# Two states of a state-space scan in one GpSimd multiply

### What does this kernel compute?

```python
def step(state, inp):
    x_t, dt_t, k_t, q_t = inp
    dtv = jax.nn.sigmoid(dt_t + dt_head_b)
    dtv = dtv / (1.0 + dtv * jnp.sum(k_t * k_t, axis=-1, keepdims=True))
    kk = k_t * k_t
    state = state * (1.0 - dtv[..., None] * kk[:, None, :]) + (x_t * dtv)[..., None] * k_t[:, None, :]
    y_t = jnp.einsum('bdn,bn->bd', state, q_t)
    return (state, y_t)
```

### What was edited?

POOL's input and read-out each work on two neighbouring states in one operation of 128x2048 elements, with one operation of each kind per eight places. A read-out of a pair waits for the scans of both states and for all sums of the pair before it; an input of a pair waits until both states that lay in its half of `st` are read out and saved. TensorE does the four sums of a pair in four places in a row, and none in the next four. The first sum stands at place 28 instead of 22, the first read-out at 27 instead of 23, and the back stage (`yz`, `yt`, `yT`, `out`, `x_scan`) and the opening of `pY` move by about four places. Buffers keep their sizes.

```diff
-    xs0=45, ..., yz0=19, yz1=19, yt0=21, yT0=20, yt1=22, yT1=22, out=25, x_scan=28, ln_d=40,
-    rows_d=42, turn_d=74, mod_d=75, score=79, scores=81, dec=11, sum=22, open0=21, open1=24, dec_t=6, saved=21,
-    scan=13, rd=23, inp=14)
+    xs0=45, ..., yz0=23, yz1=24, yt0=25, yT0=25, yt1=26, yT1=26, out=29, x_scan=31, ln_d=40,
+    rows_d=42, turn_d=74, mod_d=75, score=79, scores=81, dec=11, sum=28, open0=25, open1=26, dec_t=6, saved=21,
+    scan=13, rd=27, inp=14)
...
-            piece = nth(n, "sum", 2)
-            if 0 <= piece < 2 * DS:
-                m, t = piece // 2, piece % 2
-                if t == 0:
-                    pe.wait_ge(sem("read_out"), it * DS + m + 1)
+            after_pair = n - AT["sum"]
+            if 0 <= after_pair < 4 * DS and after_pair % 8 < 4:
+                m, t = after_pair // 8 * 2 + after_pair % 4 // 2, after_pair % 2
+                if m % 2 == 0 and t == 0:
+                    pe.wait_ge(sem("read_out"), it * DS + m + 2)
...
-            m = nth(n, "rd", 4)
-            if 0 <= m < DS:
-                pool.wait_ge(sem("scanned"), it * DT * DS + DT * m + DT)
-                pool.wait_ge(sem("summed"), it * 2 * DS + 2 * m - 2)
-                pool.tensor_tensor(sq[:, m % 2], st[:, m % 4], kqb[:, m % SLOTS, 1, :].unsqueeze(1).broadcast_to([P, DT, TB]),
-                                   ALU.mult).then_inc(sem("read_out"), 1)
-            m = nth(n, "inp", 4)
-            if 0 <= m < DS:
+            p = nth(n, "rd", 8)
+            if 0 <= p < DS // 2:
+                m = 2 * p
+                pool.wait_ge(sem("scanned"), it * DT * DS + DT * m + 2 * DT)
+                pool.wait_ge(sem("summed"), it * 2 * DS + 2 * m)
+                pool.tensor_tensor(sq[:, :], st[:, m % 4:m % 4 + 2],
+                                   kqb[:, m % SLOTS:m % SLOTS + 2, 1, :].unsqueeze(2).broadcast_to([P, 2, DT, TB]),
+                                   ALU.mult).then_inc(sem("read_out"), 2)
+            p = nth(n, "inp", 8)
+            if 0 <= p < DS // 2:
+                m = 2 * p
...
-                pool.wait_ge(sem("saved"), it * DS + m - 3)
-                pool.wait_ge(sem("read_out"), it * DS + m - 3)
-                pool.sem_inc(sem("st_free"), 1)
-                pool.tensor_tensor(st[:, m % 4], turn2(u, it, DT * TB).rearrange("p (k t) -> p k t", k=DT),
-                                   kqb[:, m % SLOTS, 0, :].unsqueeze(1).broadcast_to([P, DT, TB]), ALU.mult)\
-                    .then_inc(sem("inp"), 1)
+                pool.wait_ge(sem("saved"), it * DS + m - 2)
+                pool.wait_ge(sem("read_out"), it * DS + m - 2)
+                pool.tensor_tensor(st[:, m % 4:m % 4 + 2],
+                                   turn2(u, it, DT * TB).rearrange("p (k t) -> p k t", k=DT).unsqueeze(1)
+                                   .broadcast_to([P, 2, DT, TB]),
+                                   kqb[:, m % SLOTS:m % SLOTS + 2, 0, :].unsqueeze(2).broadcast_to([P, 2, DT, TB]), ALU.mult)\
+                    .then_inc(sem("inp"), 2)
```

More of the change, by code:

```diff
@@ L64 @@
     xs0=45, xs1=46, inz0=50, sz0=46, dkq_mm=50, dkq=52, inz1=51, sz1=52, kturn=53, kk=53, dt0=53, dt1=55, sig0=54,
-    sig1=56, den=57, nd=60, ut=61, u=69, yz0=19, yz1=19, yt0=21, yT0=20, yt1=22, yT1=22, out=25, x_scan=28, ln_d=40,
-    rows_d=42, turn_d=74, mod_d=75, score=79, scores=81, dec=11, sum=22, open0=21, open1=24, dec_t=6, saved=21,
-    scan=13, rd=23, inp=14)
+    sig1=56, den=57, nd=60, ut=61, u=69, yz0=23, yz1=24, yt0=25, yT0=25, yt1=26, yT1=26, out=29, x_scan=31, ln_d=40,
+    rows_d=42, turn_d=74, mod_d=75, score=79, scores=81, dec=11, sum=28, open0=25, open1=26, dec_t=6, saved=21,
+    scan=13, rd=27, inp=14)
 PER_BLOCK = dict(
@@ L1183, in scan_pool @@
         def scan_pool(pool, it, n):
-            m = nth(n, "rd", 4)
-            if 0 <= m < DS:
-                pool.wait_ge(sem("scanned"), it * DT * DS + DT * m + DT)
-                pool.wait_ge(sem("summed"), it * 2 * DS + 2 * m - 2)
-                pool.tensor_tensor(sq[:, m % 2], st[:, m % 4], kqb[:, m % SLOTS, 1, :].unsqueeze(1).broadcast_to([P, DT, TB]),
-                                   ALU.mult).then_inc(sem("read_out"), 1)
-            m = nth(n, "inp", 4)
-            if 0 <= m < DS:
+            p = nth(n, "rd", 8)
[9 more added lines that the diff above has]
+                m = 2 * p
                 pool.wait_ge(sem(f"kq_in{m % SLOTS // 2}"), it * (DS // SLOTS * 16) + (m // SLOTS + 1) * 16)
-                if m == 0:
+                if p == 0:
                     pool.wait_ge(sem("u"), it * 2 + 2)
-                pool.wait_ge(sem("saved"), it * DS + m - 3)
-                pool.wait_ge(sem("read_out"), it * DS + m - 3)
-                pool.sem_inc(sem("st_free"), 1)
-                pool.tensor_tensor(st[:, m % 4], turn2(u, it, DT * TB).rearrange("p (k t) -> p k t", k=DT),
-                                   kqb[:, m % SLOTS, 0, :].unsqueeze(1).broadcast_to([P, DT, TB]), ALU.mult)\
-                    .then_inc(sem("inp"), 1)
+                pool.wait_ge(sem("saved"), it * DS + m - 2)
[5 more added lines that the diff above has]
+                    .then_inc(sem("inp"), 2)
         def back_pe(pe, it, n, front):
```

### What does the profiler show before the change?

The page is one execution under the profiler, slowest core; times in us unless marked ns, Lnnn a source line. Parts: engine busy times, 40 slices in busy tenths (PEclk is TensorE's granted clock), DMA queues, the critical chain, the costliest instruction groups (busy, mean ns, idle before and its releaser), DMA issues.

```text
span 1858.7 us, 34159 instructions
## 1 busy us (share of the span) xinstructions
PE 1720.0 (93%) x12348; PEld 1482.7 (80%) x12348; DVE 1474.0 (79%) x3116; ACT 1379.3 (74%) x2705; POOL 1369.9 (74%) x644
## 2 busy tenths in 40 slices
PE   6788999999999999999999999998776999999998
PEld 5567788887878888887878888787665888899997
DVE  3547888888888888888988888898899678766663
ACT  3468879888887988888798888878643756566664
POOL 0008899898989989898998989898999234444443
PEclk9899999999999999999999999999998999999999
DMA  5011122112122212212221221222122434555552
GB/s 195 1 46 52 64 69 70 61 66 81 50 84 74 70 55 72 81 46 87 75 68 54 75 81 41 92 69 75 57 70 91 136 97 115 136 137 134 136 134 29
DMA packets 69463, 149.86 MB, mean 81 GB/s; under 512 B 5936, under 2 KB 43312, under 8 KB 68912
## 3 DMA queue, kind: packets, MB, share of 16 engines
q1 hardware_dynamic: 57008, 130.90, 20.6%
q0 software_dynamic: 12288, 16.79, 5.2%
HBM read 121.98 MB, written 17.30 MB: 75 GB/s over the span
## 4 chain that ended last, share of the span: by engine, by line
PE 77%; POOL 7%; issue 7%; DVE 5%; ACT 4%; DMA 0%; POOLq 0%; DVEq 0%; ACTq 0%
PE po L1832 9%; PE pD L1130 9%; PE ph L1832 9%; PE pY L1147 9%; PE pA L729 6%; POOL room L1188 3%; PE pA L631 3%; POOL room L1198 3%; PE pB L926 3%; PE pB L936 3%; PE pB L1226 3%; DVE room L1179 2%; PE pA L657 2%; PE pB L957 2%; PE pA L622 2%
## 5 line engine op out<-in xcount | busy, mean ns | idle before, releaser
L1198 POOL TENSOR_TENSOR room<-room 128x1024 f32<-128x1024 f32 x256 | 605.7, 2366 | 171.7 <-DVE room L1113 141.5
L1179 DVE TENSOR_TENSOR_SCAN room<-pD,last,room 128x256 f32<-128x256 f32 x1024 | 691.9, 732 | 49.3 <-PE pD L1130 37.4
L1188 POOL TENSOR_TENSOR room<-room 128x1024 f32<-128x1024 f32 x256 | 605.2, 2364 | 71.5 <-PE pY L1147 70.4
L1160 ACT ACTIVATE room<-room,fixed,kkT 128x512 f32<-128x512 f32 x512 | 406.4, 806 | 55.1 <-PE pD L1130 53.0
L1130 PE MATMUL pD<-fixed,room 128*128 128x128 f32 x2048 | 318.4, 279 | 51.2 <-DVE room L1179 47.1
L1147 PE MATMUL pY<-fixed,room 128*128 128x128 f32 x2048 | 315.9, 278 | 12.0 <-POOL room L1188 12.0
L1130 PEld LDWEIGHTS pD<-fixed,room 128*128 128x128 f32 x2048 | 243.4, 144 | 79.9 <-issue 41.7
L1147 PEld LDWEIGHTS pY<-fixed,room 128*128 128x128 f32 x2048 | 246.9, 144 | 61.0 <-POOL room L1188 25.0
L341 POOL DMA_INDIRECT xg<-xn_rows,W x64 | 67.2, 1050 | 197.1 <-DVE W L335 170.4
L1791 ACT ACTIVATE h<-ph 128x512 f32<-128x512 f32 x128 | 76.7, 599 | 138.0 <-PE ph L1832 100.0
L1832 PE MATMUL po<-w_up,h_up 128*128 128x256 f32 x512 | 149.5, 292 | 3.2 <-DVE h_rest L1699 2.6
(11 more groups left out here) (314 smaller groups left out, 3583.0 us busy)
## 6 DMA issues: line engine op xcount, KB each, us to landing
room<-kq_rows SPq DMA_DIRECT2D x128, 512.0 KB, 4.0
w_in<-w_d SPq DMA_DIRECT2D x32, 1024.0 KB
room<-ndS SPq DMA_DIRECT2D x16, 512.0 KB, 3.2
xt<-x_in SPq DMA_DIRECT2D x16, 256.0 KB, 2.9
y_out<-xo SPq DMA_DIRECT2D x16, 256.0 KB, 2.1
xn_rows<-xnC SPq DMA_DIRECT2D x16, 256.0 KB, 2.2
W<-weights SPq DMA_DIRECT2D x1, 1808.0 KB, 9.4
W<-weights SPq DMA_DIRECT2D x1, 1697.5 KB, 16.7
```

What stands on the lines that cost most here:

```text
L1160: act.activation(decT[:, m % 2, t, :], turn2(ndT, it, NT * DI, t * DI, DI), ACT.Identity, bias=ones_s[:, 0:1], scale=turn2(kkT, it, NT * D ...
L1179: dve.tensor_tensor_scan(run, pD[h][:, k2 * TB:(k2 + 1) * TB], run, last[:, bass.ds(later(it) * (DS * DT) + m * DT + k, 1)], ALU.mult, ALU ...
L1188: pool.tensor_tensor(sq[:, m % 2], st[:, m % 4], kqb[:, m % SLOTS, 1, :].unsqueeze(1).broadcast_to([P, DT, TB]), ALU.mult).then_inc(sem("r ...
L1198: pool.tensor_tensor(st[:, m % 4], turn2(u, it, DT * TB).rearrange("p (k t) -> p k t", k=DT), kqb[:, m % SLOTS, 0, :].unsqueeze(1).broadca ...
```

### How fast was the old version?

| what | value |
|---|---|
| median time | 1859.47 us |
| span of the profiled execution | 1858.7 us |
| TensorE (PE) busy | 1720.0 us, 93% |
| VectorE (DVE) busy | 1474.0 us, 79% |
| ScalarE (ACT) busy | 1379.3 us, 74% |
| GpSimd (POOL) busy | 1369.9 us, 74% |
| PE and POOL busy from 500 to 1000 us | 484.02 and 458.30 us |
| granted TensorE clock from 500 to 1000 us | 1.00 |

### What happened to the run time?

The kernel now needs 18.2% more time.

The changed kernel takes 2197.94 us (median of 4 runs, 2197.42 to 2198.13) against 1859.45 us for the kernel before on the same chip: a ratio of 1.1821, 95% interval 1.1804 to 1.1837. That is 338 us slower. The profiled execution's span is 2196.3 us.

The account below looks back on a forecast made before the run. TensorE and POOL share the limit of an 81.5 us turn; losing their drift gives about 85.3 us plus perhaps 1. About 5 us more over some 15 turns, 75 us plus a few in the drain, gives 1935 us (1870 to 1985).

Parts of the forecast that it names:

- the next read-out can't begin before the last sum: In the scan, a pair fills all of `sq`, so POOL and TensorE must alternate; about 5 us more a turn.
- in light places each eight then cost POOL's 9.3 us: Where TensorE passes eight places in 7.6 us, POOL's paired read-out and input would set the time, 9.3 us.
- gets its inputs in pairs: In the scan, VectorE's inputs arriving in pairs, together with handovers, would add perhaps 1 us a turn.
- the heavy eight places, 14.5 us: Eight places with `out`: sums stretch over 9.8 us, then the next read-out takes 4.6 us; some 14.5 us.
- POOL's saving: On POOL, half the instructions but the same elements: 4.6 to 4.7 us for a pair, so little gained.
- the prediction's case for a faster kernel: Pairs pay POOL's 0.1 us fixed cost once, TensorE's places absorb the missing buffer: 1.6 us saved a turn, near 1835 us; chance 0.15.

### Why the direction was right and the size wrong

**The main cause.** Pairs took away the slack between POOL and the other engines, and the waits that had been a state or more old became waits for work just done. The largest is the read-out's wait for the fourth sum of the pair before, which one pair buffer in `sq` forces. A read-out is POOL's multiply of the scanned states by q into `sq`, and TensorE adds its result up from there in four pieces, the sums. POOL's idle time in front of read-outs went from 71.5 to 420.4 us, and with room for a second pair and nothing else altered in the order of work the kernel fell from 2197.94 to 2012.89 us, 185 of the 338 us. That kernel ran once, and it loads only half of k and q. The lighter traffic likely explains little of the gain: of the 194.6 us that POOL idled in front of inputs in the changed kernel, 194.5 ended with VectorE's, ScalarE's or POOL's own work, and none shows as a wait for such a load. Moving the save of each state's last column from ScalarE to POOL as well gave 51 us more (1962.33 us). 103 us stay after both; in that run POOL's read-outs wait 168.0 us for scans. How much of it is the new places of the sums and the back stage was not measured by itself.

**Right: the next read-out can't begin before the last sum.** The prediction said that the pair buffer makes POOL and TensorE take turns, and that the kernel becomes slower. It did, by 18% where 4% was forecast: 2197.94 us lies far above the range of 1870 to 1985 us. The direction alone doesn't confirm the mechanism, as inputs in pairs make the kernel slower without any change to that buffer (below); the run with room for a second pair does.

**Wrong: "in light places each eight then cost POOL's 9.3 us".** This was the step that failed. It said that where TensorE has little work besides the sums, a pair of states, which takes eight places of the program, costs one read-out and one input on POOL and no more. Of the seven gaps from read-out to read-out that don't hold `out`, the back stage's projection, one took 9.2 us and six took 12.1 to 14.4. Four of the seven in a table of the changed kernel by stretches of time (us, busy time and instructions of PE, PEld, DVE, ACT, POOL; clock, DMA share, GB/s):

```profile
705.86:720.21 14.35, 14.35 (x81) 10.32 (x80) 10.67 (x29) 8.23 (x14) 9.05 (x3) 0.91 0.12 39
720.21:732.40 12.19, 12.02 (x124) 10.43 (x122) 8.98 (x21) 11.35 (x17) 9.10 (x2) 1.00 0.25 87
732.40:744.50 12.10, 8.19 (x45) 6.71 (x46) 8.97 (x20) 8.35 (x23) 9.06 (x3) 0.86 0.13 43
744.50:753.68 9.18, 6.39 (x44) 4.72 (x43) 3.66 (x6) 6.37 (x15) 9.01 (x2) 1.00 0.15 59
```

In the gap from 732.40, no engine is busy more than 9.1 of 12.1 us; that is a loop of latencies, not a full engine. The prediction took TensorE's durations and names no wait of TensorE for another engine but the one for the read-out itself. The fourth sum stands behind a transpose of decay factors that waits for VectorE's first scan of the pair after next, and that scan needs an input that POOL can write only after the very read-out that is to be summed. With the sums placed ahead of the transposes, the two gaps of 12.1 us from 732.40 and from 784.80 fell to 9.2 us and the kernel to 2116.01 us: without this loop the 9.3 us held for them. It is not the only miss: in the first two rows TensorE is busy nearly throughout, and with the sums ahead these two gaps still took 12.9 and 12.2 us with TensorE always busy. There TensorE's own work sets the pace, and those places were not light.

**Wrong: VectorE "gets its inputs in pairs", "perhaps 1 us" a turn.** The prediction put handovers and the later inputs of VectorE's scans at about 1 us of a turn, the period in which one block of tokens is scanned. The kernel before with its inputs in pairs and nothing else took 2180.78 us, 320 us more, some 21 us a turn. A paired input (POOL's multiply by k, into the room of an older pair) waits for the save of a state that POOL read out one operation earlier, and ScalarE does that save in its own program order. With the save on POOL the same kernel took 1919.27 us. In the changed kernel this wait is mostly hidden behind the one for the sums: 38.1 us of POOL's idle time end with it, against 398.5 with paired inputs alone. So the losses do not add: paired inputs alone cost 320 us, paired read-outs with their new places alone 183 us (2043.75 us with single inputs), both together 338.

**Mis-sized: the heavy eight places, 14.5 us.** These are the ones in which `out` stands between the sums, put at 9.8 us for the sums and 4.6 us for the next read-out. They took 17.6 us. The sums themselves stretched over 10.0 us (774.63 to 784.63), near the estimate of 9.8, but TensorE began them 2.9 us after the read-out had ended at 771.73, because a transpose of the back stage waited for ScalarE first, and it and other work stood ahead of the first sum (L1147):

```profile
772.84 0.63 PE L1222 MATMUL pB<-fixed,tmpT 128*128 128x128 f32 x4 [1.72 <-ACT xraw L1240]
773.30 0.60 PE L1130 MATMUL pD<-fixed,room 128*128 128x128 f32 x4
773.74 1.06 PE L631 MATMUL pA<-fixed,w_in 128*128 128x128 f32 x8
774.63 0.60 PE L1147 MATMUL pY<-fixed,room 128*128 128x128 f32 x4
```

**Right in kind, small: POOL's saving.** A pair was put at 4.6 to 4.7 us and took 4.53, so an operation has a fixed part of about 0.2 us (an estimate, 2 x 2.365 - 4.53), where the prediction's case for a faster kernel took 0.1. The Trainium skill's GPSIMD Engine Reference, in its section "Elementwise — side-by-side cycle accounting", puts a `tensor_tensor` add of 2048 fp32 elements at 4497 ns; the trace agrees, with 4531 ns for a multiply of 128x2048. POOL is busy 33 us less over the kernel, and that is spent several times over in waiting.

### What carries over to other kernels?

Before two operations are merged, ask of each wait how old the work is that it waits for, in operations of the waiting engine: a merged operation waits for the later of its two inputs, frees both buffers late, and needs twice the room to keep the same distance. Then walk the loop through every engine's program order, small operations included, until it comes back to its start; the length of that loop is the price of a step, and busy times don't show it. When one wait is removed, look at once for the next: here the sums' wait hid the save's, and that hid the scans'.

### What did the runs show of the hardware that was not expected?

A save of 128x4 elements costs 0.20 us on ScalarE and 0.19 us on POOL, but moving it from ScalarE's order to POOL's was worth 262 us in the kernel with paired inputs alone.

TensorE's granted clock fell in the changed kernel: 1.00 from 500 to 1000 us before, between 0.90 and 0.97 in stretches of 50 us after, and 0.924 over the whole run (0.979 before). A group of eight matmuls, L650, took 1.89 us before; after the change it took 3.62 us, beginning 2.6 us after TensorE had stood still for 3.00 us. The granted clock from 757.9 to 761.4 us was 0.50, the lower of the two levels (1.2 in place of 2.4 GHz). The group before, then the end of the wait and the group after:

```profile
717.82 1.89 PE L650 MATMUL pA<-W,hA 128*128 128x256 f32 x8
```

```profile
755.35 0.63 PE L1130 MATMUL pD<-fixed,room 128*128 128x128 f32 x4 [3.00 <-DVE room L1179]
757.91 3.62 PE L650 MATMUL pA<-W,hA 128*128 128x256 f32 x8
```

The Trainium skill's page "TensorE: Matmul & The Clock Gate" says in its Part 1 that the default is the throttled state and that activity releases it; the trace agrees, as the slow group follows idle time. So waiting costs TensorE some speed as well: for the same 12348 instructions it was busy 1851.3 us in place of 1720.0. How much of these 131 us lies in the 338 us was not separated.
